# Gathers of an attention loop over graph edges: which earlier group must have landed before the next is issued

### What is the reference?

```python
h = (x @ W).reshape(n, HEADS, OUT_C)             # 6250 x 8 x 32
a1 = jnp.sum(h * attn_l, axis=-1)
a2 = jnp.sum(h * attn_r, axis=-1)
e = a1[src] + a2[dst]
e = jax.nn.leaky_relu(e, negative_slope=NEG_SLOPE)
seg_max = jax.ops.segment_max(e, dst, num_segments=n)
...
ex = jnp.exp(e - seg_max[dst])
denom = jax.ops.segment_sum(ex, dst, num_segments=n)
alpha = ex / denom[dst]
message = h[src] * alpha[:, :, None]
out = jax.ops.segment_sum(message, dst, num_segments=n)
```

### What was edited?

The wait ahead of a group's gathers in the attention loop is for the landing of group g - 2, where it was group g - 1. The relation loop is not touched.

```diff
         for g in range(z.NGT):
             if g >= R:
                 p.wait_ge(room, g - R + 1)
-            if landed and g >= 1:
-                p.wait_ge(gathered[(g - 1) % R], 16 * G * ((g - 1) // R + 1))
+            if landed and g >= 2:
+                p.wait_ge(gathered[(g - 2) % R], 16 * G * ((g - 2) // R + 1))
             p.sem_inc(go, 1)
             for j in range(G):
                 p.indirect_dma_start(ring[:, (g % R) * G + j, :], None, table,
```

### Where does the old version spend its time?

How to read it: one execution, slowest core, us unless ns; L and a number is a source line. 1 busy time by engine, 2 the same in 40 slices (tenths; PEclk the granted TensorE clock), 3 DMA queues, 4 the chain that set the end, 5 groups by cost and what they waited for, 6 DMA issues and landing times. The chain is left out here.

```text
span 7273.9 us, 102556 instructions
## 1 busy us (share of the span) xinstructions
PE 5182.2 (71%) x25352; PEld 3643.3 (50%) x25607; DVE 4196.6 (58%) x9436; ACT 1495.1 (21%) x2795; POOL 3732.2 (51%) x3885
## 2 busy tenths in 40 slices
PE   6856666666666666449958999777777777665495
PEld 4435545454545454336635444465555555554363
DVE  4337777777777777733446000377777776766433
ACT  1212222222222222224422333100000000000131
POOL 3446666666666666231233000477777777775324
PEclk8978888888888888759979999888888888887598
DMA  4523333333333333322321444333333333333244
GB/s 147 171 76 90 90 90 90 91 90 91 90 90 90 91 90 91 83 102 92 100 84 68 164 160 165 129 109 108 108 108 109 108 108 109 106 105 99 82 127 141
DMA packets 360152, 770.67 MB, mean 106 GB/s; under 512 B 91010, under 2 KB 225056, under 8 KB 346720
## 3 DMA queue, kind: packets, MB, share of 16 engines
q0 software_dynamic: 174720, 490.64, 23.9%
q1 hardware_dynamic: 178256, 272.40, 10.9%
q10 hardware_dynamic: 7056, 6.43, 0.3%
HBM read 575.54 MB, written 208.31 MB: 108 GB/s over the span
## 5 line engine op out<-in xcount | busy, mean ns | idle before, releaser
L855 POOL DMA_INDIRECT rg_ring<-y_dram,src_at x1624 | 1550.7, 955 | 1195.5 <-POOLq L933 700.9
L855 POOL DMA_INDIRECT ga_ring<-h_dram,src_at x1624 | 1560.8, 961 | 995.2 <-issue 920.6
L1640 PE MATMUL rg_psS<-rg_ring,rg_hot_w 128*128 x4032 | 1162.3, 452 | 412.7 <-SPq L832 315.2
L1066 PE MATMUL ga_psS<-ga_msg,ga_hot 128*128 128x280 f32 x4032 | 1332.6, 496 | 18.3 <-DVE ga_msg L1203 12.9
L1640 PEld LDWEIGHTS rg_psS<-rg_ring,rg_hot_w 128*128 128x128 f32 x4032 | 912.7, 231 | 658.5 <-issue 492.9
L1066 PEld LDWEIGHTS ga_psS<-ga_msg,ga_hot 128*128 128x128 f32 x4032 | 966.3, 247 | 312.6 <-DVE ga_msg L1203 32.1
L1753 DVE TENSOR_SCALAR rg_hot_t<-rg_psB,pair_node,place 128x1024 bf16<-128x1024 f32 x255 | 341.2, 1338 | 615.7 <-PE rg_psB L942 615.7
L1449 PE MATMUL rr_psY<-rr_wr,rr_xt 128*128 128x512 f32 x1568 | 676.1, 594 | 2.5 <-DMA rr_xt<-x_dram 2.5
L1203 DVE SCALAR_TENSOR_TENSOR ga_msg<-ga_psW,ga_ring 128x2112 f32<-128x2112 f32 x253 | 591.7, 2339 | 0.0
L1104 PE MATMUL ga_psI<-ident,ga_sta 128*64 128x128 f32 x257 | 90.4, 352 | 688.7 <-ACT ga_sta L1041 688.6
L1449 PEld LDWEIGHTS rr_psY<-rr_wr,rr_xt 128*128 128x128 f32 x1568 | 298.7, 191 | 377.9 <-issue 374.6
(11 more groups left out here) (336 smaller groups left out, 7357.1 us busy)
## 6 DMA issues: line engine op xcount, KB each, us to landing
y_dram<-rr_big SPq DMA_DIRECT2D x98, 1024.0 KB, 3.8
f_x<-xg_dram SPq DMA_DIRECT2D x224, 128.0 KB, 2.1
yg_dram<-f_y SPq DMA_DIRECT2D x224, 128.0 KB, 1.7
ga_ring<-h_dram,src_at POOLq DMA_INDIRECT x1624
rg_ring<-y_dram,src_at POOLq DMA_INDIRECT x1624
xg_dram<-x SPq DMA_DIRECT2D x2, 6272.0 KB, 35.1
f_w<-L_ffn_W SPq DMA_DIRECT2D x16, 512.0 KB
h_dram<-op_row SPq DMA_DIRECT2D x49, 136.0 KB
```

Source lines behind the costliest of these rows:

```text
L855: p.indirect_dma_start(ring[:, (g % R) * G + j, :], None, table, bass.IndirectOffsetOnAxis(ap=rows[:, g * G + j:g * G + j + 1], axis=0)).t ...
L1066: o = pe.matmul(psS[:, u % 2, 0:MROW], hot[:, u, j, :], msg[:, u % 2, j, :], start=j == 0, stop=j == G - 1)
L1640: o = pe.matmul(psS[:, u % 2, 0:C], hot_w[:, u % 2, j, :], rows[:, j, :], start=j == 0, stop=j == G - 1)
```

### How fast was the old version?

| what | value |
|---|---|
| time, median of 3 | 7264.18 us |
| span of the profiled execution | 7273.9 us |
| PE busy | 5182.2 us (71%) |
| DVE busy | 4196.6 us (58%) |
| POOL busy | 3732.2 us (51%) |
| ACT busy | 1495.1 us (21%) |
| gathers of the attention loop | 1624, 1560.8 us busy, mean 961 ns, 995.2 us idle before them |
| gathers of the relation loop | 1624, 1550.7 us busy, mean 955 ns, 1195.5 us idle before them |

### What was predicted before the run?

Gathers were taken to set the attention loop's pace: 505 us saved at the relation loop's rate, less about 60 us for imperfect meshing, leaves about 445 us; 7264 - 445 = 6819 us, predicted as 6820 us, range 6765 to 6900.

### Did it help?

Run time went down by 6.7%.

The kernel takes 6779.94 us (median of 4 runs, 6779.9 to 6782.09) against 7265.03 us before, measured beside it: a ratio of 0.9332, 95% interval 0.9319 to 0.9346, or 485 us less. The profiled execution after has a span of 6780.2 us.

The account below looks back on a forecast made before the run.

Parts of the forecast that it names:

- The gathers bound the loop before: Attention loop before: gathers set the pace, 1.571 us of GpSimd's time each, 12.57 us for a group of eight.
- The new wait is always met: Attention loop: the last-but-one group landed during the 10 us its successor was issued, so waiting for it holds nothing back.
- The rate without the wait can be read from the relation loop: Attention gathers would fall from 1.571 to the relation loop's 1.260 us each, saving 505 us over 1624 gathers.
- Compute is nearly as slow, and the two limits will not mesh: Attention loop: compute takes 9.80 us a group against 10.08 for gathers; about 60 us taken off the saving for imperfect meshing.
- Two groups in the air might slow each other's gathers: Attention loop rival: gathers take 1.6 us instead of 1.26, giving about 7310 us; chance of slower by over 0.2% 0.02.

### Why was the prediction right, and which term was mis-sized?

The main cause is that the landing of a group's last gather no longer stands in series with the issue of the next group. Before, GpSimd issued the eighth gather of each group, idled about 2.6 us while its rows landed and then began the next group, so a group cost 12.5 us; after, a gather starts every 1.26 us across the boundaries, and a group costs about 10.1 us. Over the 1624 gathers the idle time ahead of them fell from 995.2 to 510.7 us, or by 484.5 us, beside 485 us measured: 463 us of it at the 202 boundaries of groups, and 21 us in a rarer gap ahead of the second gather of every ninth group, whose cause stays open. With the kernel before waiting for only seven of the eight gathers, the gap was 1.33 us and the time 7014.9 us: 254 us of gain for 202 gaps shortened by 1.26 us each.

Point by point:

- *The gathers bound the loop before.* Right. The readers' waits showed it: over the loop ScalarE waited 1039.6 us for the report of a landed group, TensorE 688.6 us for the scores that ScalarE stages, and VectorE 549.5 us for the scores that TensorE turns. After the change these waits were 274.2, 145.6 and 79.6 us.
- *The new wait is always met.* Right. Without any landing wait the kernel took 6782.9 us, the same as with it (6779.9 us, with the same ratio of 0.9332 to the kernel before measured beside each).
- *The rate without the wait can be read from the relation loop of the second layer, whose gathers have no landing wait: 1.260 us a gather, worth 505 us if nothing else limits.* Right to 3%. Over the loop a gather came every 2543.7 / 1623 = 1.567 us before and 2055.3 / 1623 = 1.266 us after, 488 us. The 17 us between have two parts. The 1000 us that were read before the change were a little slower than the whole loop (1.571 and 1.567 us, 6 to 7 us in all). And the loop after took 1.266 us a gather and not 1.260, about 10 us in all: half of it is one wait of 5.32 us for a free slot, at 538.61 us, and the rest a few ns on every gather.
- *Compute is nearly as slow, and the two limits will not mesh; 60 us are taken off.* This is the mis-sized term. The compute of a step, one pair of a group of edges and a block of nodes, was read well (7.88 us, against 7.92 us when an eighth of the gathers was left out and compute set the pace), but the loss in meshing was guessed. The pace of the gathers leaves room for no more than the 10 us just named, and they almost never stopped for the readers: in the whole loop they waited 8.4 us in all for a free slot. With 9.8 us of compute a group against 10.1 us of gathers, the readers emptied the ring in time, the seven groups of buffers into which the rows are gathered. Without the 60 us the forecast would have been 7264 - 505 = 6759 us, 21 us too low; with them it was 6820 us, 40 us too high. That it came so near is in part luck, since the 60 us also paid for the 17 us of the rate, which had nothing to do with them.
- *Two groups in the air might slow each other's gathers (about 7310 us).* Not so. After the change a gather starts every 1.26 us, as in the relation loop, and the median of its record is 957 ns before and after. In the kernel before with the eighth gather on a semaphore of its own, the time from issue to landing can be read from the trace, a median of 2.8 us. At one gather every 1.26 us that is an estimate of two or three gathers in the air at once, no more than there had been inside a group before the change.

How near the other limit lies: with one gather in eight left out, the time fell only to 6744.9 us, 38 us below the run without landing waits, and then GpSimd waited for free slots (109.5 us in 1000). With VectorE's scaling of the running sums (0.42 us) left out of each step, it did not fall at all (6784.8 us). After the change the gathers set the loop, and compute stands about 38 us behind.

How the old gap is made up can be read too. From the start of the eighth gather to the start of the next group's first one it was 3.55 us (0.96 us of record and 2.59 us of idle time). With the 2.8 us from issue to landing that is an estimate of 0.75 us between the landing and the next gather, of which 0.30 us stands between any two gathers. The Trainium skill, "DMA: Bandwidth & Descriptors", in its section on the anatomy of a DMA on the GpSimd path, gives a fixed 2.0 us plus the bytes at 436 GB/s, most of the fixed part being the confirmation that the last byte has landed; for 128 x 272 x 4 = 139264 bytes that is an estimate of 2.3 us. The 2.8 us measured are of that size, half a microsecond longer.

### What carries over to other kernels?

Here the record of a gather on GpSimd ended with the issue, not with the landing (0.96 us of record, 2.8 us from issue to landing): the wait for the landing ahead of the next issue put that latency into the loop once per group, and the wait one group further back cost nothing. Look for a gap that repeats with the group and ends on a transfer's landing, and price the change with the same instruction in a loop that lacks the wait. When a second limit lies close behind and a ring stands between, don't take off a loss for it by guess: compare the two rates per group first. Here the second was the faster one by only 9.8 to 10.1 us, and the first was reached almost whole.

### What was not expected of the hardware?

The pace of the issue is very steady. Inside a group before, apart from the rarer gap named above, and almost throughout after, GpSimd starts a gather every 1.26 us, with VectorE 72% busy (before) and 89 to 91% busy (after), and with 90 or 112 GB/s moved. Windows of the kernel before and of the kernel after: time and instructions of each engine, granted TensorE clock, DMA share and GB/s.

```profile
1500.00:2000.00 500.00, 333.30 (x2154) 244.18 (x2175) 359.35 (x1036) 137.50 (x199) 305.42 (x318) 0.83 0.33 90
```

```profile
600.00:1100.00 500.00, 395.74 (x2780) 275.77 (x2779) 456.62 (x1331) 172.73 (x252) 379.36 (x397) 0.93 0.41 112
1100.00:1600.00 500.00, 391.88 (x2719) 280.49 (x2717) 446.73 (x1296) 168.25 (x245) 379.36 (x397) 0.89 0.41 112
1600.00:2100.00 500.00, 392.58 (x2692) 281.11 (x2693) 445.75 (x1294) 170.59 (x247) 379.37 (x397) 0.89 0.41 112
```

The granted clock of TensorE, a mean between its levels of 1.2 and 2.4 GHz, rose from 0.83 to 0.89 and more once TensorE waited less for scores (688.6 us over the loop before, 145.6 us after), and the mean of a message matmul fell from 496 to 457 ns. That came with the gain and does not make it: before the change, steps that waited for no gather already took 7.81 us, less than the gathers after the change allow (10.1 us a group of 252 / 203 = 1.24 steps, or 8.1 us a step).

From 600 to 1100 us after the change VectorE is as busy (456.62 us) as with one gather in eight left out (456.60 us), and it waits for no turned scores at the head of a step:

```profile
L1152 DVE TENSOR_TENSOR ga_ends<-ga_psI,last 128x64 f32<-128x64 f32 x64 | 13.4, 209 | 10.1 <-issue 10.1
```

So there the steps run at compute's own pace; later, at 446 us, the gathers set it. The likely reason, not tested, is the lead of the gathers at the start: they began 51 us ahead of the first message (422.4 and 473.9 us), and compute lives on that until it is used up. It fits that the one long wait of GpSimd for a free slot comes early, when the ring is full:

```profile
538.61 0.95 POOL L855 DMA_INDIRECT ga_ring<-h_dram,src_at  x1 [5.32 <-SPq L838]
```
